# Preparation by channel quarters in a six-slot ring, with edge fixes after the shifted copies

## What was changed

- Images are cut by channel quarters, not by pixels, so a quarter's group norm is complete when that quarter has landed. Statistics, mean, variance, root, scaling and logits run by quarter. `xt` has six slots in place of five.
- The edge corrections of a convolution tile (`rims`, on GpSimd) now come after the shifted copies and act on all 128 partitions in two additions; before, they came ahead of the copies on 32 partitions in three operations. The copies wait for the load alone. The ring of `xs` tiles has three buffers in place of four.
- An image's filters take 42 slots in place of 26, the next image still starts 16 slots later, and the last image's late pieces are moved together. ACT makes the second shifted copy too, nearly throughout `prepare`.
- Of the 64 steps 17 now run in `prepare`, 18 in `forward` and 29 in `mix`. The ring of weight blocks has six places in place of five.

```diff
-XR, WR, ST = 4, 4, 3
-RIM_OPS = 3
+PIECE = 4096
+XR, WR, ST = 3, 4, 3
+RIM_OPS = 2
-PERIOD, SPAN = 16, 26
+PERIOD, SPAN, LAST_SOONER = 16, 42, 11
-CONV_AT = (1, 11, 12, 13, 14, 15)
-LAST_CONV_AT = (16, 18, 20, 21, 23, 24, 25)
+CONV_AT = (7, 11, 13, 14)
+COPY_AT = (3, 6, 9, 12, 14)
+LAST_CONV_AT = (17, 23, 24, 25, 26, 27, 28, 29, 30, 31)
-XSLOTS = NCH + 1
+XSLOTS = T + 2
-PLACES = [("var", 0), ("rows", 0, 4), ("rows", 0, 11), ...      # 13 steps in forward
+PLACES = [("pair", 0), ("pair", 0), ("pair", 0), ("mean", 0), ...  # 18 steps in forward
-WRING = 5
+WRING = 6
...
+def plan_copies():
+    copied, done, plan = 0, -1, []
+    for s, n in enumerate(SLOT_STEP):
+        if n is not None:
+            copied, done = max(copied, n + 1), n
+        if s >= SHIFT_FROM:
+            copied = max(copied, done + COPY_AHEAD + 1)
+        elif s > PERIOD and s % PERIOD in COPY_AT:
+            copied = max(copied, min(copied + 1, done + XR + 1))
+        plan.append(copied)
+    return plan
...
     def rims(self, pool, n):
-        pool.wait_ge(self.xs_in[n % XR], 16 * (n // XR + 1))
-        ... copy into the outer columns, 32 partitions
-        ... rows += edge, sides += edge, 32 partitions
+        ... edge_rows, edge_sides = rim * mask, 128 partitions
+        pool.wait_ge(self.shifted, n + 1)
+        ... rows += edge_rows, sides += edge_sides, 128 partitions
     def copy(self, act, n):
-        act.wait_ge(self.rimmed, RIM_OPS * (n + 1))
+        act.wait_ge(self.xs_in[n % XR], 16 * (n // XR + 1))
     def products(self, pe, n, half):
         if half == 0:
-            pe.wait_ge(self.shifted, n + 1)
+            pe.wait_ge(self.rimmed, RIM_OPS * (n + 1))
...
+        def slot_of(b, q):
+            return (T * b + q) % XSLOTS
+        def load_x(eng, b, q):
+            eng.dma_start(xt[:, slot_of(b, q)], x_pix[b, q], max_dma_last_dim=PIECE).then_inc(x_in[slot_of(b, q)], 16)
...
             def logits(b, q):
-                pe.wait_ge(s_kws, 4 * b + q + 1)
-                for c in range(CG // 4 * q, CG // 4 * (q + 1)):
+                pe.wait_ge(s_kws, T * b + q + 1)
+                for c in range(QCG):
                     for a in range(4):
                         for h in range(2):
-                            rhs = x[part, first:first + NCH, :, h, c, :].rearrange("p s i n -> p (s i) n")
+                            ins = mm(z_ps[...], kws[part, QCG * q + c, :], x[part, slot_of(b, q), c, h]...)
```

More of the change, by code:

```diff
@@ L97, in order_steps @@
     order, slots, group = [], [], None
-    for s in range(READY[-1] + 1):
+    for s in range(READY[-1] + 2):
         free = s - START[-1] in LAST_CONV_AT if s >= START[-1] + PERIOD else s % PERIOD in CONV_AT
@@ L125 @@
[L125 to L130, removed]
@@ L177, in __init__ @@
         self.edge_mask = sb("edge_mask", [P, EDGE])
-        self.edge = sb("edge", [P, PAIRQ, EDGE])
+        self.edge_rows = sb("edge_rows", [P, PAIRQ, 2])
+        self.edge_sides = sb("edge_sides", [P, PAIRQ * SIDES * KBLK])
         self.stage = sb("stage", [P, ST, NB])
@@ L246, in rims @@
             pool.wait_ge(self.rimmed, RIM_OPS * n)
[L247 removed]
+        pairs = self.rim[:, img, pair:pair + PAIRQ].unsqueeze(2)
         self.nc.gpsimd.tensor_tensor(
[L249 to L252 removed]
@@ L261, in rims @@
-        self.nc.gpsimd.tensor_tensor(
-            sides, sides, self.edge[0:QP, :, 0:2 * KBLK].rearrange("p q (k s) -> p q k s", s=2), ALU.add
-        ).then_inc(self.rimmed, 1)
+            self.edge_rows[:], pairs.broadcast_to([P, PAIRQ, 2]),
+            self.edge_mask[:, SIDES * KBLK:].unsqueeze(1).broadcast_to([P, PAIRQ, 2]), ALU.mult).then_inc(self.edged, 1)
+        self.nc.gpsimd.tensor_tensor(
+            self.edge_sides[:].rearrange("p (q s) -> p q s", q=PAIRQ), pairs.broadcast_to([P, PAIRQ, SIDES * KBLK]),
+            self.edge_mask[:, 0:SIDES * KBLK].unsqueeze(1).broadcast_to([P, PAIRQ, SIDES * KBLK]), ALU.mult).then_inc(self.edged, 1)
@@ L342, in __init__ @@
         self.wts, self.y_blk = wts, y_blk
-        self.weights = [shared[:, slot] for slot in (1, 2, 4, 0, 3)]
-        self.img = [shared[:, slot].rearrange("p (c w) -> p c w", w=W) for slot in (0, 3)]
+        self.weights = [shared[:, slot] for slot in range(XSLOTS)]
+        self.img = [shared[:, slot].rearrange("p (c w) -> p c w", w=W) for slot in (XSLOTS - 2, XSLOTS - 1)]
         self.w_in = [sem(f"w_in{i}") for i in range(WRING)]
@@ L465, in prepare @@
                                     "wsum", "turn", "rsum"))
-        s_fstat, s_fmv, s_lndev, s_lnvar, s_relu = (sem("s_" + n) for n in ("fstat", "fmv", "lndev", "lnvar", "relu"))
+        s_scales, s_zpart, s_fstat, s_fmv, s_lndev, s_lnvar, s_relu = (sem("s_" + n) for n in ("scales", "zpart", "fstat", "fmv", "lndev", "lnvar", "relu"))
         p_centre, p_band, p_fshift, p_bias_sel = (sem("p_" + n) for n in ("centre", "band", "fshift", "bias_sel"))
@@ L476, in prepare, with wait_x, pieces_at, known_steps @@
         NCONST, NDENSE = 16 * len(loads), 16 * len(dense_loads)
[L478 to L485, removed]
-        block = ctx.enter_context(nc.Block())
[L489 to L499, removed]
+        def slot_of(b, q):
+            return (T * b + q) % XSLOTS
+        def wait_x(eng, b, q):
+            eng.wait_ge(x_in[slot_of(b, q)], 16 * ((T * b + q) // XSLOTS + 1))
+        def load_x(eng, b, q):
+            eng.dma_start(xt[:, slot_of(b, q)], x_pix[b, q], max_dma_last_dim=PIECE).then_inc(x_in[slot_of(b, q)], 16)
+        block = ctx.enter_context(nc.Block())
+        def pieces_at(s, table, pieces):
+            found = []
+            for b in range(IMGS):
+                for at, names in sorted(table.items()):
+                    if START[b] + (LAST_AT.get(at, at) if b == IMGS - 1 else at) == s:
+                        found += [(pieces[name], b) for name in names]
+            return found
+        def known_steps(s, since):
+            return next((i for i, k in enumerate(ORDER) if since[STEPS[k][0]] > s), NSTEP) - 1
         @block.sync
@@ L519, in next_bands, with image_in @@
                 conv.upto("bands", min(last, (done + 1) // GSTEPS + BR - 1), lambda g: conv.load_bands(sp, g))
[L521 to L528, removed]
+            def image_in(i):
+                sp.wait_ge(pe_step["taps"], T * (IMGS - 1) - 1 + i // 2)
+                spectral.load_image(sp, conv, i)
             pieces = {"band_out": band_out, "bands_in": bands_in}
-            for i in range(IMGS - 1):
-                pieces[f"spectral{i}"] = lambda b, i=i: in_last(b, i)
             def step(n, work):
@@ L541, in step @@
                 next_bands(done[0])
[L543 to L546, removed]
+            for q in range(2):
+                load_x(sp, 0, q)
+            sp.wait_ge(consts_in, NCONST)
+            for q in range(2, T):
+                load_x(sp, 0, q)
+            for q in range(2):
+                load_x(sp, 1, q)
             sp.wait_ge(bandw_clear, 1)
@@ L549, in _ @@
                          ).then_inc(conv.pad_stored, 16)
-            sp.wait_ge(conv.xs_clear, 1)
+            wait_x(sp, 0, T - 1)
             conv.upto("load", XR - 1, lambda m: conv.load(sp, m))
-            schedule(step, pieces, SP_AT)
+            for s, n in enumerate(SLOT_STEP):
+                step(n, pieces_at(s, SP_AT, pieces))
+                if s in IMAGE_AT:
+                    image_in(IMAGE_AT[s])
         @block.gpsimd
         def _(pool):
-            nc.gpsimd.memset(conv.xs[:], 0.0).then_inc(conv.xs_clear, 1)
             nc.gpsimd.memset(bandw[:], 0.0).then_inc(bandw_clear, 1)
             pool.wait_ge(consts_in, NCONST)
-            def ahead(n):
-                conv.rims(pool, n)
-                conv.expand(pool, n)
             def band_fill(b):
@@ L585, in band_fill @@
                                             turn_mask[:, q // TPAIRS:q // TPAIRS + 1], None, ALU.mult).then_inc(p_bias_sel, 1)
-            def step(n, work):
-                for piece, b in work:
+            done = -1
+            for s, n in enumerate(SLOT_STEP):
+                done = done if n is None else n
+                for piece, b in pieces_at(s, POOL_AT, {"band_fill": band_fill}):
                     piece(b)
-            schedule(step, {"band_fill": band_fill}, POOL_AT, ("expand", EXPAND_AHEAD, ahead))
+                conv.upto("expand", min(done + EXPAND_AHEAD, known_steps(s, READY)), lambda m: conv.expand(pool, m))
+                conv.upto("rim", min(COPIED[s] - 1, known_steps(s, RIMMED)), lambda m: conv.rims(pool, m))
         @block.scalar
@@ L663, in conv1, with both_copies @@
                                          scale=rstds[:, b % 2, t:t + 1], accum_out=fsum[:, t:t + 1]).then_inc(act_conv1, 1)
-            pieces = {"root": take_root, "exp": exponent, "peer_exp": peer_exp, "ln_root": ln_root, "early_image": early_image,
+            pieces = {"exp": exponent, "peer_exp": peer_exp, "ln_root": ln_root,
```

(143 more changed lines are left out.)

295 lines of the change are left out of this document (144 added, 151 removed).

## What the kernel has to compute

```python
x = x + _L0_conv_ref(_gn(x), ...)   # _gn: 32 groups of 16 channels
x = x + _L1_conv_ref(_gn(x), ...)
# _L0_conv_ref
key = softmax(einsum('bchw,oc->bohw', x, K_w) + K_b, over the 49 taps and pixels' axis 1)
filters = einsum('bcn,bnk->bck', query, key)            # "gather": 49 taps for each channel
filters = einsum('bcij,oc->boij', filters, conv0_w) + conv0_b
filters = relu(layernorm(filters over c, i, j) * ln_w + ln_b)
filters = einsum('bcij,oc->boij', filters, conv1_w) + conv1_b
out = depthwise 7x7 convolution of x with filters, zero padding 3
# _L1_conv_ref
x_ft = fft2(x)                                          # only rows :64 and -64: of 512 channels are mixed
out1 = einsum('bixy,ioxy->boxy', x_ft[:, :64], w1); out2 = einsum('bixy,ioxy->boxy', x_ft[:, -64:], w2)
out = real(ifft2(concat(out1, 0, out2)))
```

## The kernel as it stood

| what | value |
|---|---|
| median of 3 runs | 917.74 us (911.04 to 921.37) |
| the profiled execution's own time | 912.6 us |
| its span, slowest core | 910.7 us (all cores 887.9 to 910.7) |
| busy: PE / weight loads / DVE / ACT / POOL | 602.2 / 373.3 / 394.4 / 329.5 / 257.1 us |
| moved by DMA | 184.37 MB, mean 202 GB/s |

### One profiled run, no edit

The page is one execution under the profiler, slowest core; times in us unless marked ns, Lnnn a source line. Parts: engine busy times, 40 slices in busy tenths (PEclk is TensorE's granted clock), DMA queues, the critical chain, the costliest instruction groups (busy, mean ns, idle before and its releaser), DMA issues. The chain is left out here.

```text
span 910.7 us, 21076 instructions; the slowest of 8 cores (887.9 to 910.7 us)
## 1 busy us (share of the span) xinstructions
PE 602.2 (66%) x9250; PEld 373.3 (41%) x9250; DVE 394.4 (43%) x756; ACT 329.5 (36%) x425; POOL 257.1 (28%) x430
## 2 busy tenths in 40 slices
PE   0188499459985996774284683567755677567645
PEld 0043454234643372452163462434433444345535
DVE  3748858434853271461421613233322324342217
ACT  0101104684246124763275472134433433334100
POOL 4000002640222023773543634133153314440000
PEclk9998588668675766665598695777877878979778
DMA  9844606941393528634649557999999989988658
GB/s 282 267 112 154 217 1 139 297 132 28 62 297 94 97 43 243 204 116 94 111 141 233 140 174 219 297 262 306 303 298 304 285 270 319 317 276 300 263 121 278
DMA packets 86484, 184.37 MB, mean 202 GB/s; under 512 B 48568, under 2 KB 66744, under 8 KB 77048
## 3 DMA queue, kind: packets, MB, share of 16 engines
q1 hardware_dynamic: 77032, 83.32, 34.6%
q10 hardware_dynamic: 9360, 99.70, 33.6%
HBM read 152.32 MB, written 30.68 MB: 201 GB/s over the span
## 5 line engine op out<-in xcount | busy, mean ns | idle before, releaser
L328 PE MATMUL conv_ps<-xs,ws 128*32 128x256 f32 x2048 | 174.7, 496 | 43.5 <-DMA ident<-in_ident 12.6
L285 ACT COPY xs<-xs 32x2512 f32<-32x2512 f32 x64 | 146.4, 2287 | 71.7 <-POOL xs L261 62.8
L304 DVE COPY xs<-xs 64x2504 f32<-64x2504 f32 x50 | 80.3, 1608 | 208.8 <-ACT xs L285 208.7
L328 PEld LDWEIGHTS conv_ps<-xs,ws 128*32 128x32 f32 x2048 | 75.3, 137 | 130.2 <-issue 74.7
L1460 PE MATMUL m_ps<-xt,xr 128*32 128x64 f32 x4224 | 80.2, 235 | 46.6 <-issue 44.3
L276 POOL TENSOR_TENSOR ws<-bands,ch_mask 128x256 f32<-128x256 f32 x128 | 86.9, 695 | 71.0 <-DMA bands<-band 71.0
L1460 PEld LDWEIGHTS m_ps<-xt,xr 128*32 128x32 f32 x4224 | 72.8, 120 | 59.3 <-issue 57.0
L706 DVE BATCH_NORM_STATS2 stats<-xt 128x6 f32<-128x256 f32 x256 | 84.8, 410 | 24.2 <-DMA xt<-in_x_pix 24.2
L253 POOL COPY xs<-rim 32x144 f32<-32x144 f32 x64 | 26.1, 408 | 239.6 <-DMA xs<-in_x_steps 239.4
L794 DVE STREAM_TRANSPOSE xt<-xt 128x1024 f32<-128x1024 f32 x64 | 73.0, 1206 | 0.0
L923 PE MATMUL z_ps<-xt,kws 32*64 32x512 f32 x1024 | 67.2, 679 | 4.3 <-DVE kws L748 4.3
(11 more groups left out here) (132 smaller groups left out, 675.2 us busy)
## 6 DMA issues: line engine op xcount, KB each, us to landing
xt<-in_wts ACTq DMA_DIRECT2D x31, 2048.0 KB, 12.3
xt<-in_x_pix ACTq DMA_DIRECT2D x11, 2048.0 KB, 14.2
xs<-in_x_steps SPq DMA_DIRECT2D x64, 315.0 KB, 6.2
y_rest<-stage SPq DMA_DIRECT2D x48, 256.0 KB, 5.7
xt<-in_x_pix SPq DMA_DIRECT2D x5, 2048.0 KB, 18.2
bands<-band SPq DMA_DIRECT2D x16, 512.0 KB, 14.0
spec<-xh SPq DMA_DIRECT2D x2, 2112.0 KB, 11.1
y_blk<-stage SPq DMA_DIRECT2D x16, 256.0 KB, 3.3
```

What stands on the lines that cost most here:

```text
L285: self.nc.scalar.copy(self.xs[QP:2 * QP, n % XR, :, 0:ERUN - 1], self.xs[0:QP, n % XR, :, 1:ERUN]).then_inc(self.copied, 1)
L304: self.nc.vector.tensor_copy(self.xs[2 * QP:4 * QP, n % XR, :, 0:ERUN - 2], self.xs[0:2 * QP, n % XR, :, 2:ERUN]).then_inc(self.shifted, 1)
L328: ins = self.nc.tensor.matmul(self.ps[n % 2][QP * q:QP * (q + 1), part], lhs, rhs, start=s == 0, stop=s == 1)
```

## Measured

Slower: a run takes 5.2% more time than it did.

| | median | runs |
|---|---|---|
| before | 914.39 us | 904.85 to 921.37 |
| changed | 957.92 us | 945.97 to 964.74 |

Ratio 1.0516, with a 95% interval of 1.0449 to 1.0582. The profiled execution of the changed kernel (964.74 us) was a slow one, so its stages add up to about 54 us more than those before, where the times differ by 43.5 us.

The account below looks back on a forecast made before the run. Preparation was held by TensorE and waits between engines, the mix by DMA. Terms 15 + 20 - 12 + 2 gave 25 us less from 917.7, adjusted a little for longer chains of small operations: 895 us, range 872 to 918.

Parts of the forecast that it names:

- What bounds the mix: Mix: held by DMA, 0.94 to 0.97 busy, so length follows bytes; two more steps, one weight block less, about 2 us gained.
- The rival: With three buffers ScalarE stands at the mix's copies, 3 us per pair, preparation gains only 10: about 935 us; slower 0.12.
- Five more steps in the forward stage: Forward stage: five more steps, partly in its waits for statistics, give back about 12 us.
- The tail of the preparation: Last image's tail, at the end of the preparation: gets about 10 us back.
- The periods: Between the exponents of four images: ten steps leave the first 64 slots, 3 to 4 us each, up to 30 us less.
- The start: Start of the preparation: first logits run while later quarters land, so the first exponent comes about 15 us earlier.

## Looking back

### Why the prediction was wrong

Predicted were 895 us (872 to 918) and a faster kernel; measured were 957.9 us, 5% slower. The main cause is the ring of three tile buffers under copies that are asked for two steps ahead. In the trace each engine takes its queue in order: ScalarE stands at the copy of a tile whose load went out late (71.4 us in the mix), VectorE stands behind it, and the small copies that the spectral products need stand behind them. With a fourth buffer in the forward and mix stages alone the kernel took 908.6 us, as much as before the change, and the kernel before with three buffers in place of four took 973.1 us. A second cause is 25 us in the tail of the preparation: with the first weight blocks issued a few slots later it took 932.4 us. With both it took 886.2 us.

Point by point:

- **What bounds the mix.** The prediction said that the mix is held by DMA, so that its length follows from its bytes, 2 us less. It measured 338.9 us in place of 319.2. This is the step that failed first. A high DMA share did not show that TensorE waited for the bytes. In the kernel before, the weight blocks issued in the mix landed 17 us or more ahead of their first product on every core (median 31 to 33), and in the changed kernel 22 us or more (median 48 to 50), so later bytes were not what it stood for. What grew was the time from a product's end to ScalarE's copy of it: 8 to 20 us over the mix before, 62 to 70 us in the changed kernel, 9 to 13 us with the fourth buffer. The DMA share fell along, to 0.87 at 271 GB/s. With the copies, shifts and edge fixes asked for later, and the same three buffers and bytes, the mix took 312.2 us and this time was 12 to 14 us. With four buffers the mix was 308.0 us, 11 us shorter than before the change in spite of two more steps. What set the length of the mix before the change stays open.
- **The rival was named, and added up wrongly.** The way to the other side was just this stand of ScalarE at the copy, at 3 us for each of 14 pairs, with a chance of 0.12 for a slower kernel. Measured by moving the requests it is 26.7 us of the mix, or 1.9 us for each pair, of which the clock may have a part. The price was near; what it lacked was the weight. Its time of 935 us does not follow from its own terms either: 917.7 us, less 10 for the preparation, plus 12 and less 2 for the other stages, plus 42 for the pairs, are 960 us. That this is near the measured 957.9 us is luck, as the preparation did not gain 10 us but lost 9. The ring and its use could be read from the source. The load of tile n+3 needs step n to be done, and the copy of tile n+2 is asked for at step n. So at the second step of a pair, n+1, ScalarE is asked for the copy of tile n+3, whose load went out only when the first step of that same pair ended.
- **Five more steps in the forward stage** were put at 12 us. The stage from the first copy of the FFT to its last grew by 16.8 us, with one more step in it; with a fourth buffer it grew by 5.7. So some 11 us of the growth are the ring's. The other four of the five steps lie ahead of that stage, in the tail.
- **The tail of the preparation** was put at 10 us for its added steps, and grew by 40, with two more steps in it. This term missed by its kind: 24 us are the stand of SyncE's queue on a store of the third image's bands, issued while 8 MB of weight blocks were under way, 25.5 to 28.9 us on every core and 2.5 to 3.4 us when the blocks went out later. The remaining 16 us (added steps and shorter distances between the last image's pieces) were not taken apart by a run. With both causes taken out (886.2 us), tail and forward stage together grew by 17 us where the prediction had 22.
- **The periods** were put at up to 30 us less and gave 28.3, but the count under it does not fit the stretch. Ten steps leave the first 64 slots, yet the first and the last exponent also moved to ten slots later (from slot 6 to slot 16 of an image), so between them ran 12 steps before and 7 now: five fewer. At the 3 to 4 us of the prediction these are 15 to 20 us, and TensorE's busy time in the convolution there fell from 35 to 17 us (medians of the eight cores). Fewer steps shorten the periods, as predicted, but the match of the size is in part luck: where the other 10 us come from, no run shows.
- **The start** was put at 15 us less and gave 3. Quarter by quarter the statistics are early, but TensorE did not get its first logits until 38.5 us. The changed kernel's timeline shows why:

```profile
14.83 4.84 DVE L722 BATCH_NORM_STATS2 stats<-xt 128x6 f32<-128x512 f32 x8 [14.83 <-DMA xt<-in_x_pix]
...
23.40 6.15 SPq L510 DMA_DIRECT2D xt<-in_x_pix  x4
...
23.43 0.59 PE L911 MATMUL head_ps<-msum,group_avg 128*128 128x4 f32 x2 [23.43 <-DMA c1b<-in_c_b]
...
27.18 0.42 DVE L759 TENSOR_TENSOR kws<-kw,rstd 128x256 f32<-128x256 f32 x1
...
37.98 0.59 PE L915 MATMUL head_ps<-dsum,group_avg 128*128 128x4 f32 x2 [4.77 <-DVE dsum L741]
38.51 6.61 PE L955 MATMUL z_ps<-xt,kws 32*64 32x512 f32 x64
```

  The quarter's statistics end at 19.7 us, the last small constant lands at 23.4, the scaled weights are ready at 27.6, and the logits of the first quarter stand in TensorE's queue behind the variance of the second, which waits for VectorE until 38.0. The last two quarters are also loaded later than before: SyncE issues them only at 23.4 us, when the constants have landed, and the fourth landed at 40.9 us, where the last part of the image in the kernel before had landed at 32.7 us. The early start on the first quarter is spent on the order of the queue and on these late loads; no run set the two apart.
- **The end** was not in the sum, and grew by 8.7 us. With a fourth buffer it was 43.5 us, with three and the mix mended still 50.3, and in the old kernel with three buffers 48.8. In these runs it goes with the ring's size and not with how the mix runs; why is open.

### What to carry to other kernels

Shrinking a ring by one buffer is priced by asking, for each in-order queue, which step's end lets the awaited load be issued, and what stands behind that wait; an asked-for distance of two with three buffers leaves one step of slack, and none where steps come in pairs (here 49 us, and 61 us in the kernel before). When memory forces the small ring in one stage, take the buffer back in the stages that have room, or put the request where its load has landed. A small store whose landing others wait for goes out ahead of bulk prefetches. A high DMA share alone does not show that a stage is bound by DMA: look how long before its use each bulk load has landed. And count the steps between the very two events that bound the stretch, when the events move as well.

### What the hardware showed that had not been expected

Issuing a transfer is not always short. The two parts of the third image's band store held SyncE's queue for 25.5 to 28.9 us while 8 MB of weight blocks, issued by ScalarE, were under way, and for 2.5 to 3.4 us on the same cores when they were not. The Trainium skill, page "DMA: Bandwidth & Descriptors", section "Issuing engines are not separate DMA queues", says that transfers begun by different engines run on the same 16 DMA engines and interleave, and that the time to initiate one "is usually small relative to the DMA itself". These rows agree with the first half. The second half holds for the 2.5 us and not for the stand: on core 0 it was 28.7 us, longer than any of the four 2 MB blocks took from its issue to its landing (14.3 to 27.0 us). Cutting the rows of the bulk loads did not matter for it: with whole rows the issue took 25.3 to 30.6 us. It is not tied to this store either: in the kernel with the fourth buffer one core of eight stood 27.1 us at the image load ahead of it, and 9.5 us at the store.
